# The attention-bias loop: the x table scaled once a phase, three merged steps of 16 in place of four, six relus of 16 on VectorE in place of five

### Which function is being tuned?

```python
pos = grid_q[:, :, None, :] - grid_kv[:, None, :, :]
bias = jnp.sign(pos) * jnp.log1p(jnp.abs(pos))
bias = jax.nn.relu(bias @ cpb_w1 + cpb_b1)          # 2 -> 64
bias = jax.nn.relu(bias @ cpb_w2 + cpb_b2)          # 64 -> 64
bias = (bias @ cpb_w3 + cpb_b3).reshape(b, GROUPS, H * W, Hd * Wd)
sim = jnp.einsum('bhid,bhjd->bhij', qh, kh) + bias  # 1024 x 64, 16 times
attn = jax.nn.softmax(sim, axis=-1)
out = jnp.einsum('bhij,bhjd->bhid', attn, vh)
```

### Which lines change?

VectorE multiplies the x table of a phase by the weight column in place (`table_x`), for the first phase ahead of the loop and for each later one at step 18 of the phase before it, and the first layer becomes a plain tensor-tensor subtraction or maximum. Steps with number 15 of 16 are merged no longer: they take subtraction and relu, without the bf16 products. VectorE does the relus of steps 0, 2, 5, 8, 10 and 13 of 16 in place of 0, 2, 4, 8 and 10; ScalarE those of 1, 4, 6, 9, 12, 14 and 15 in place of 1, 5, 6, 9, 12, 13 and 14.

```diff
--- before.py
+++ after.py
@@ -717,7 +717,8 @@
         TOTAL = G * STEPS
         GROUP = 4
         AHEAD = 3
-        VECTOR_RELUS = (0, 2, 4, 8, 10)
+        VECTOR_RELUS = (0, 2, 5, 8, 10, 13)
+        DVE_TABLE = 18
         with ExitStack() as mid:
             def msem(name):
                 return mid.enter_context(nc.semaphore(name))
@@ -725,7 +726,7 @@
             z1_free = msem("z1_free")
             z1_ready, h1_ready_v, h1_ready_a, h2_ready = (
                 msem(n) for n in "z1_ready h1_ready_v h1_ready_a h2_ready".split())
-            tab_ready = msem("tab_ready")
+            tab_ready, tabx_ready = msem("tab_ready"), msem("tabx_ready")
             block = mid.enter_context(nc.Block())
 
             AT_SCORES, AT_TURN, AT_MAX, AT_SHIFT, AT_AV = 1, 2, 3, 4, 6
@@ -733,7 +734,7 @@
             DVE_MAX, DVE_ROW, DVE_REST, DVE_LOW, DVE_OUT = 16, 20, 21, 24, 31
 
             def merged(s):
-                return s % MERGE == MERGE - 1
+                return s % MERGE == MERGE - 1 and s % 16 != 15
 
             def on_vector(s):
                 return s % 16 in VECTOR_RELUS
@@ -875,10 +876,17 @@
 
                     b, f = s // JF % NB, point(s % JF)
                     dve.wait_ge(z1_free, s + 1)
-                    nc.vector.scalar_tensor_tensor(
+                    nc.vector.tensor_tensor(
                         z1[:, s % Z_RING], tab[b][0][:, f, :].unsqueeze(1).to_broadcast([P, W, W]),
-                        cols[:, C_W1:C_W1 + 1], tab[b][1][:, f, :].unsqueeze(2).to_broadcast([P, W, W]),
-                        ALU.mult, ALU.max if merged(s) else ALU.subtract).then_inc(z1_ready, 1)
+                        tab[b][1][:, f, :].unsqueeze(2).to_broadcast([P, W, W]),
+                        ALU.max if merged(s) else ALU.subtract).then_inc(z1_ready, 1)
+
+                def table_x(p):
+
+                    if p >= 1:
+                        dve.wait_ge(tab_ready, p)
+                    t = tab[p % NB][0].rearrange("p f w -> p (f w)")
+                    nc.vector.tensor_scalar(t, t, cols[:, C_W1:C_W1 + 1], None, ALU.mult).then_inc(tabx_ready, 1)
 
                 def relu1(s):
 
@@ -886,12 +894,15 @@
                     dve.wait_ge(z1_ready, s + 1)
                     nc.vector.tensor_scalar(z, z, 0.0, None, ALU.max).then_inc(h1_ready_v, 1)
 
+                table_x(0)
                 AT = {DVE_MAX: "max", DVE_ROW: "row", DVE_REST: "rest", DVE_LOW: "low", DVE_OUT: "out"}
                 for s in range(TOTAL):
                     p, k = divmod(s, JF)
-                    if k == 0 and p >= 1:
-                        dve.wait_ge(tab_ready, p)
+                    if k == 0:
+                        dve.wait_ge(tabx_ready, p + 1)
                     first(s)
+                    if k == DVE_TABLE and p + 1 < TOTAL // JF:
+                        table_x(p + 1)
                     if s >= 1 and on_vector(s - 1):
                         relu1(s - 1)
                     if k in AT and p >= 1:
```

### Where does the old version spend its time?

The page is one execution under the profiler, slowest core; times in us unless marked ns, Lnnn a source line. Parts: engine busy times, 40 slices in busy tenths (PEclk is TensorE's granted clock), DMA queues, the critical chain, the costliest instruction groups (busy, mean ns, idle before and its releaser), DMA issues. The chain is left out here.

```text
span 1219.9 us, 24276 instructions
## 1 busy us (share of the span) xinstructions
PE 1101.7 (90%) x9912; PEld 479.7 (39%) x9912; DVE 1022.1 (84%) x1324; ACT 936.6 (77%) x1120; POOL 133.9 (11%) x102
## 2 busy tenths in 40 slices
PE   5359999999999999999999999999899978988563
PEld 3212222332332323323233233232488866766343
DVE  7779999999999999999999999999455558888443
ACT  3659999999999999999999999999745533554321
POOL 0010110101101101011011010100000021022152
PEclk9579999999999999999999999999899999999677
DMA  3161010110101101101011010500000010002044
GB/s 111 45 231 30 6 36 1 36 35 2 36 1 36 36 2 36 35 2 36 2 35 36 1 36 15 174 2 1 1 1 1 1 69 1 2 19 101 16 124 159
DMA packets 25516, 47.29 MB, mean 39 GB/s; under 512 B 5188, under 2 KB 13073, under 8 KB 24511
## 3 DMA queue, kind: packets, MB, share of 16 engines
q1 hardware_dynamic: 23680, 42.50, 11.7%
q0 software_dynamic: 1728, 3.25, 0.8%
HBM read 35.12 MB, written 12.10 MB: 39 GB/s over the span
## 5 line engine op out<-in xcount | busy, mean ns | idle before, releaser
L878 DVE SCALAR_TENSOR_TENSOR front_arena<-t_tm,cols_sb 128x1024 f32<-128x1024 f32 x512 | 641.4, 1297 | 9.6 <-PEq L806 9.1
L824 PE MATMUL ps<-front_arena,pbw_sb 64*64 64x512 f32 x4096 | 483.8, 601 | 14.2 <-DVE front_arena L887 10.4
L920 ACT ACTIVATE front_arena<-ps,cols_sb 128x1024 f32<-128x1024 f32 x384 | 421.3, 1121 | 38.8 <-PE ps L824 38.8
L824 PEld LDWEIGHTS ps<-front_arena,pbw_sb 64*64 64x64 f32 x4096 | 135.8, 132 | 355.9 <-ACT front_arena L920 222.3
L844 PE MATMUL ps<-front_arena,pbw_sb 128*32 128x512 f32 x2048 | 246.1, 598 | 0.0
L908 ACT ACTIVATE front_arena<-front_arena 128x1024 f32<-128x1024 f32 x224 | 237.8, 1062 | 8.8 <-DVE front_arena L878 8.8
L920 ACT ACTIVATE front_arena<-ps,pb_merged 128x1024 f32<-128x1024 f32 x128 | 145.0, 1133 | 0.0
L790 POOL TENSOR_SCALAR t_tm<-t_tm,negs 128x1024 f32<-128x1024 f32 x15 | 69.1, 4610 | 629.2 <-DMA t_tm<-log_offsets 629.1
L887 DVE TENSOR_SCALAR front_arena<-front_arena 128x1024 f32<-128x1024 f32 x160 | 109.1, 682 | 0.0
L844 PEld LDWEIGHTS ps<-front_arena,pbw_sb 128*32 128x32 f32 x2048 | 53.4, 109 | 128.6 <-issue 78.6
L831 PE MATMUL ps<-yp,alpha 64*64 64x512 bf16 x512 | 50.7, 376 | 0.0
(11 more groups left out here) (257 smaller groups left out, 1211.7 us busy)
## 6 DMA issues: line engine op xcount, KB each, us to landing
t_tm<-log_offsets SPq DMA_DIRECT2D x64, 256.0 KB, 4.7
expert_in<-front_arena SPq DMA_DIRECT2D x4, 514.0 KB
tail_arena<-expert_in SPq DMA_DIRECT2D x16, 128.5 KB, 2.2
x_cm<-in_x_cm SPq DMA_DIRECT2D x2, 1024.0 KB, 6.2
mlp_w_sb<-in_mlp_t SPq DMA_DIRECT2D x2, 1024.0 KB, 7.5
ew_a_sb<-in_ew_t SPq DMA_DIRECT2D x1, 2048.0 KB, 13.1
token_out<-front_arena SPq DMA_DIRECT2D x4, 512.0 KB
mlp_w_sb<-in_ew_t SPq DMA_DIRECT2D x1, 2048.0 KB, 7.3
```

The costliest lines, as they stand in the source:

```text
L824: last = pe.matmul(ps[i * HID:(i + 1) * HID, bank(s) + j, :], w2[r], h1[r, i * IB:(i + 1) * IB], start=True, stop=not merged(s))
L878: nc.vector.scalar_tensor_tensor(z1[:, s % Z_RING], tab[b][0][:, f, :].unsqueeze(1).to_broadcast([P, W, W]), cols[:, C_W1:C_W1 + 1], tab[b ...
L920: nc.scalar.activation(h2[:, s % H2_RING].rearrange("p j n -> p (j n)"), ps[:, bank(s):bank(s) + 2, :].rearrange("p a n -> p (a n)"), ACT. ...
```

### How long did it take before?

| what | value |
|---|---|
| median of 3 runs | 1223.95 us (1221.34 to 1226.43) |
| the profiled execution's own time, its span | 1221.66 us, 1219.9 us |
| TensorE busy, whole span | 1101.7 us (90%) |
| VectorE busy, whole span | 1022.1 us (84%) |
| ScalarE busy, whole span | 936.6 us (77%) |
| 440 to 590 us, in the loop: TensorE, VectorE, ScalarE busy | 149.87, 145.05, 143.10 of 150 us |
| granted TensorE clock, 440 to 590 us | 1.00 |
| GpSimd busy, whole span | 133.9 us (11%) |

### What did the forecast say?

TensorE was taken to bound the attention loop, with VectorE and ScalarE close behind. Removing 32 sets of remainder products at 0.32 us gave 10.2 us, taken as 9 to 10, hence 1214.5 us, range 1206 to 1227.

### What happened to the run time?

The edit hardly moved the run time (-0.46%).

The kernel after takes 1218.64 us (median of 20 runs, 1216.14 to 1221.51) against 1225.0 us before, measured beside it. The ratio is 0.9954 with a 95% interval of 0.9945 to 0.9964: faster by 4.4 to 6.7 us, half a per cent. The profiled execution took 1217.10 us, with a span of 1215.3 us.

What follows compares the result with a forecast made beforehand.

Steps and rivals of the forecast that it cites:

- TensorE sets the pace: Attention loop: TensorE takes 5.73 us per group of four steps; eight groups are 45.8 us of a phase of about 48.2.
- Without a hole: Attention loop: with all relus ready, TensorE runs four steps from 503.48 to 509.21 us, 5.73 us, without a pause.
- A set of remainder products is worth 0.32 us, 10.2 us in all: TensorE, attention loop: 32 of 128 merged steps lose their bf16 products, 10.2 us by starts, at most 12.8 by records.
- The first layer without the scalar column takes 1226 ns, not 1297: VectorE, first layer: a plain subtraction of two 128x1024 operands saves 0.071 us each, 36.4 us over 512.
- VectorE must not eat the gain, and has a margin: VectorE, loop: 21.8 us of relus and 10.9 of scalings against 36.4 saved, net -3.7 us; 23.0 us of waits remain.
- The strongest way to slower: VectorE, first layer: subtraction stays at 1297 ns, 32.7 us more work against 23.0 of waits; kernel ends at about 1234 us.

### Why was the prediction right, and which of its terms were mis-sized?

In each phase of the loop TensorE does eight groups: the second layer of four steps, then a third layer. The main cause: TensorE's own stream of products sets the length of the attention loop, and 32 steps no longer send it four bf16 remainder products. With these products alone taken out the loop was 7.0 us shorter (769.99 us between first and last third layer, against 777.01) and the kernel took 1219.39 us against 1225.35; with all parts of the change it was 6.9 us shorter. The kernel gained 4.4 to 6.7 us, forecast were 9 to 10 and a time of 1214.5; measured were 1218.64. The range of 1206 to 1227 us holds the kernel before as well, so that the time lies in it says little for the mechanism. The kernel is 0.46% faster (0.36 to 0.55%); the prediction gave 0.60 to more than 0.5% and 0.29 to less. Of the 4.1 us between 1214.5 and 1218.64, 1.05 us is the kernel before, which took 1225.0 us where the prediction had 1223.95.

- *TensorE sets the pace.* It held in the main. The six groups of a phase that kept their products have the same length in both kernels to 0.01 us, though VectorE's work was rearranged under them. "Without a hole" holds for the group that the prediction read, not for all: in the two groups that lost products TensorE stands 0.25 to 0.37 us for ScalarE, in both kernels. A phase lasts 49.3 us (the sum of the eight groups before), not 48.2; the sum for the gain does not use that.
- *A set of remainder products is worth 0.32 us, 10.2 us in all.* This term was mis-sized, and it is most of the miss. The prediction took the distance from the start of the bf16 products to the start of the third layer. Part of that distance belongs to the change from one stage to the next, and stays: from the start of the last four second-layer products to the start of the third layer 507.29 - 506.54 = 0.75 us pass with the set between them, and 517.40 - 516.87 = 0.53 without it, though four such products inside a step are followed by the next after 0.43. Some 0.1 of the 0.32 us is paid by whatever stands last. Measured per set were 0.215 us, 6.9 us in all.
- *The first layer without the scalar column takes 1226 ns, not 1297.* It measured 1228, so 512 x 0.069 = 35 us left VectorE by the records, as forecast. The relus took 683 ns for 682; the scalings inside the loop took about 745 ns, a little more than a relu of that size. In sum VectorE's busy time fell by 4.7 us; forecast were 3.7.
- *VectorE must not eat the gain, and has a margin.* It did not, but the cheaper operation was no condition of the gain. With the new steps and relus and the old operation the kernel took 1218.80 us, as fast as with the whole change; VectorE's waits for TensorE between 140 and 860 us fell from 26.7 to 2.1 us and just sufficed. The cheaper operation alone, with the old steps, took 1226.44 us against 1225.35, no difference (0.9990 to 1.0019). What it buys is room: in the kernel after VectorE waits 25.1 us in that window.
- *The strongest way to slower: the first layer's operation stays at 1297 ns, with the table scaling on top.* It did not come about. The run with the old operation leaves out the scaling, so it doesn't price that case.
- *Left out: the start of the loop.* The prediction put all 16 scalings on VectorE's margin, but the first stands ahead of the first layer with nothing to hide it, and took 1.46 us there; why twice as long as the others stays open. The first third layer came 1.20 us later. With that scaling moved into VectorE's idle time ahead of the loop the first product started at 74.69 us in place of 76.26, with the loop's length unchanged.

The sum with these two terms put right is 6.9 - 1.2 = 5.7 us, inside the measured interval.

That VectorE was 97% busy between 440 and 590 us before did not make it a bound: neither more room for it (the cheaper operation alone) nor less (the new steps with the old operation) changed a group's length beyond what the products account for. ScalarE, 95% busy there, is a bound for a moment: in the kernel before it runs from 510.30 us past the end of the group at 520.08 without a pause, and TensorE stands for it in that group. The removed products come behind that stand, in the last step of the group, and so count in full. That products ahead of it would have counted for less, and that a quicker ScalarE would shorten these two groups, is argued; no run tried either.

Why the subtraction costs nearly twice the relu on the same 128x1024 values: the Trainium skill, VectorE: DVE Perf Modes, section "Why `tensor_tensor` can't do 2×_2P or 4×", says that an operation with one tensor may use both read ports for it, while one with two tensors needs the second port for the other. The trace agrees: 683 ns with one tensor, 1228 with two.

### What carries over to other kernels?

Price an operation that is to leave the bounding engine by what the stretch around it becomes without it, not by its record or by the distance to the next start: that distance also holds the handover to the next stage, which stays. Where a loop repeats, compare the lengths of its groups by place; here they repeat to 0.01 us, so that 0.2 us per group was plain where runs of one kernel differ by 5 us. And a preparation that is hidden in every turn of a loop still stands bare ahead of the first: put that one into the stage before.

### What did the runs show of the hardware that was not expected?

GpSimd's table operation, 4.4 to 5.1 us from the second on in the loop before, took 15.5 to 18.2 us in eight of the 15 phases of the kernel after, and 3.3 to 3.7 in the other seven. Its own busy time went from 133.9 to 231.4 us, and the loop took no notice. Two of them, from GpSimd's timeline:

```profile
518.24 18.05 POOL L791 TENSOR_SCALAR t_tm<-t_tm,negs 128x1024 f32<-128x1024 f32 x1 [30.83 <-DMA t_tm<-log_offsets]
566.78 3.33 POOL L791 TENSOR_SCALAR t_tm<-t_tm,negs 128x1024 f32<-128x1024 f32 x1 [30.49 <-DMA t_tm<-log_offsets]
```

and VectorE beside them:

```profile
536.17 0.69 DVE L680 TENSOR_REDUCE small<-ps 128x32 f32<-128x512 f32 x1 [0.95 <-PE ps L655]
...
539.87 0.74 DVE L889 TENSOR_SCALAR t_tm<-t_tm,cols_sb 128x1024 f32<-128x1024 f32 x1
```

```profile
566.85 4.33 DVE L879 TENSOR_TENSOR front_arena<-t_tm 128x1024 f32<-128x1024 f32 x3
...
571.70 3.48 DVE L879 TENSOR_TENSOR front_arena<-t_tm 128x1024 f32<-128x1024 f32 x3
```

The long one began under a running subtraction and ended at 536.29 us, just after VectorE's first wait (0.95 us, until 536.17); between them VectorE ran without a pause. The short one began ahead of the next subtraction, and then VectorE was the one held up: three subtractions took 4.33 us in place of 3.48. The Trainium skill, SBUF — State Buffer, section "SBUF: two separate sides", says that VectorE and GpSimd share a pair of ports as an exclusive lock, taken for a whole instruction, for which a VectorE operation with two tensors in SBUF competes. The traces agree in that each engine holds the other up. They do not agree with a lock for a whole instruction: VectorE lost 0.85 us to a GpSimd operation with a record of 3.33 us, and GpSimd's long record spans a whole chain of VectorE instructions (records of GpSimd are rough). What decides how long GpSimd stays out is open. With the scalar column in the operation it took at most 5.2 us in all three kernels that have it, and with the plain operation and five relus of 16 at most 4.5; with the whole change and the first scaling moved ahead of the loop it was 12 of 15 that took 15.5 to 18.3 us. No run was made to tell why. It can matter, since VectorE's next scaling waits for that table: it began at 539.87 us, 3.6 us after GpSimd was done.
